# A selective scan whose C products are added in pairs on GpSimd before TensorE sums them

### What is the reference?

```python
def step(h, inp):
    dt_t, B_t, C_t, x_t = inp
    h = h * jnp.exp(dt_t[..., None] * A) + (dt_t * x_t)[..., None] * B_t[:, None, :]
    return (h, jnp.einsum('nds,ns->nd', h, C_t))
...
y = ys.transpose(1, 0, 2) + xc * D
y = y * jax.nn.silu(z)
return y @ out_proj_W.T
```

### What does the change do?

The ring `hs` grows from five to six tiles. Outside steps 38 to 69 of an image (the stretch of the 5x5 taps) and outside the last two steps of a unit, GpSimd follows the product of each odd step with an in-place addition: the tile of the even step before it takes up that of the odd step. TensorE then sums the pair's tile alone, three steps after the odd step, in place of two sums. The other steps are summed one by one, two steps later, as before. The waits on `scan_y` count sums in place of steps. The six 96 x 96 tiles of block 3 (`cT` to `gw`) move into the shared work tile, into words that block 0 uses at another time.

```diff
-        NH = 5
+        NH = 6
         hs = sb("hs", [128, NH, DT_T, HALF])
...
+        cT, m2T, lg, lg2, at, gw = (at_work(4352 + C * k, C, C) for k in range(6))
...
+        Y_LAG, PAIR_LAG = 2, 3
...
-        def scan_pe_y(pe, n):
-
-            i, hf, s = step_of(n)
-            pe.wait_ge(S("scan_hc"), n + 1)
-            if s == 0 and n:
+        ALONE = range(38, 70)
+
+        def paired(n):
+
+            return n % DS < DS - 2 and n not in ALONE
+
+        sums = {}
+        summed = {}
+        for n in range(STEPS):
+            if not paired(n):
+                sums.setdefault(n + Y_LAG, []).append((n,))
+            elif n % 2:
+                sums.setdefault(n + PAIR_LAG, []).append((n - 1, n))
+        for m in sorted(sums):
+            for steps in sums[m]:
+                count = max(summed.values(), default=0) + 1
+                for n in steps:
+                    summed[n] = count
+        pairs_at = {n: 1 + sum(paired(m) for m in range(1, n, 2)) for n in range(1, STEPS, 2) if paired(n)}
+
+        def scan_pe_y(pe, steps):
+
+            n = steps[0]
+            if len(steps) == 2:
+                pe.wait_ge(S("scan_pair"), pairs_at[steps[1]])
+            else:
+                pe.wait_ge(S("scan_hc"), n + 1)
+            if n % DS == 0 and n:
                 pe.wait_ge(S("scan_y_left"), n // DS)
             for t in range(DT_T):
-                ins = nc.tensor.matmul(PY[:, t, :], ident[:], hs[:, n % NH, t, :], start=(s == 0), stop=(s == DS - 1))
+                ins = nc.tensor.matmul(PY[:, t, :], ident[:], hs[:, n % NH, t, :], start=(n % DS == 0), stop=(steps[-1] % DS == DS - 1))
             ins.then_inc(S("scan_y"), 1)
...
             if n >= NH:
-                dve.wait_ge(S("scan_y"), n - NH + 1)
+                dve.wait_ge(S("scan_y"), summed[n - NH])
...
             nc.gpsimd.tensor_tensor(hs[:, n % NH], hs[:, n % NH],
                                     cc[:, q % NC, n % PER].unsqueeze(1).broadcast_to([128, DT_T, HALF]), ALU.mult).then_inc(S("scan_hc"), 1)
+            if n in pairs_at:
+                pool.wait_ge(S("scan_hc"), n + 1)
+                nc.gpsimd.tensor_tensor(hs[:, (n - 1) % NH], hs[:, (n - 1) % NH], hs[:, n % NH], ALU.add).then_inc(S("scan_pair"), 1)
...
-            dve.wait_ge(S("scan_y"), DS * (k + 1))
+            dve.wait_ge(S("scan_y"), summed[DS * (k + 1) - 1])
...
-        Y_LAG, SKIP_LAG, GATE_LAG, OUT_LAG, KEEP_LAG = 2, 3, 3, 4, 5
+        SKIP_LAG, GATE_LAG, OUT_LAG, KEEP_LAG = 3, 3, 4, 5
...
-                if 0 <= n - Y_LAG < STEPS:
-                    scan_pe_y(pe, n - Y_LAG)
+                for steps in sums.get(n, []):
+                    scan_pe_y(pe, steps)
```

More of the change, by code:

```diff
@@ L160, in conv_stack_kernel @@
         s3 = sb("s3", [C, 10])
[L161 to L166, removed]
         def col(name):
```

### What does the profiler show before the change?

How to read it: one execution, slowest core, us unless ns; L and a number is a source line. 1 busy time by engine, 2 the same in 40 slices (tenths; PEclk the granted TensorE clock), 3 DMA queues, 4 the chain that set the end, 5 groups by cost and what they waited for, 6 DMA issues and landing times. The chain is left out here.

```text
span 17449.9 us, 148892 instructions
## 1 busy us (share of the span) xinstructions
PE 13544.6 (78%) x45110; PEld 5743.3 (33%) x45110; DVE 13762.1 (79%) x16228; ACT 9153.4 (52%) x14169; POOL 10810.3 (62%) x6179
## 2 busy tenths in 40 slices
PE   6777787777787777887777877778877778777786
PEld 3333333333333333333333333333333333333332
DVE  4888877888877888778877788887788777888875
ACT  4555555555555555555555555555555555555553
POOL 3666655666656666556666566665566665666655
PEclk8888888888888888888888888888888888888887
DMA  1121111212111211112121112111121211121111
GB/s 51 61 68 64 65 62 57 69 63 69 63 61 61 69 63 63 63 57 69 63 68 62 61 61 68 64 63 63 59 68 64 68 62 61 62 67 64 63 64 47
DMA packets 393264, 1100.01 MB, mean 63 GB/s; under 512 B 59507, under 2 KB 116597, under 8 KB 392231
## 3 DMA queue, kind: packets, MB, share of 16 engines
q1 hardware_dynamic: 392361, 1089.18, 19.2%
HBM read 930.35 MB, written 46.33 MB: 56 GB/s over the span
## 5 line engine op out<-in xcount | busy, mean ns | idle before, releaser
L813 POOL TENSOR_TENSOR hs<-hs,cc 128x1024 f32<-128x1024 f32 x3072 | 7285.0, 2372 | 3359.1 <-DVE hs L800 3234.3
L760 PE MATMUL PY<-hs,ident 128*128 128x512 f32 x12288 | 7072.1, 706 | 623.5 <-POOL hs L813 518.5
L777 ACT ACTIVATE da<-dt,neg_a 128x512 f32<-128x512 f32 x6144 | 4198.8, 715 | 5281.2 <-DVE hs L800 4431.4
L760 PEld LDWEIGHTS PY<-hs,ident 128*128 128x128 f32 x12288 | 2649.5, 222 | 3593.1 <-issue 2547.7
L787 DVE TENSOR_TENSOR PD<-u,PBB 128x512 f32<-128x512 f32 x3072 | 2125.9, 692 | 1128.1 <-PE PBB L750 952.7
L750 PE MATMUL PBB<-bc_s,sel 96*128 96x512 bf16 x3072 | 1305.5, 427 | 1665.3 <-DVE hs L800 1456.2
L788 DVE TENSOR_TENSOR PBB<-u,PBB 128x512 f32<-128x512 f32 x3072 | 2113.4, 688 | 0.0
L809 POOL COPY carry<-hs 128x2 f32<-128x2 f32 x1536 | 339.0, 221 | 2798.6 <-DVE hs L800 2798.6
L800 DVE TENSOR_TENSOR_SCAN hs<-da,carry,PD 128x512 f32<-128x512 f32 x1536 | 1955.3, 1273 | 2.9
L800 DVE TENSOR_TENSOR_SCAN hs<-da,carry,PBB 128x512 f32<-128x512 f32 x1536 | 1924.8, 1253 | 0.0
L800 DVE TENSOR_TENSOR_SCAN hs<-da,PD 128x512 f32<-128x512 f32 x1536 | 1860.3, 1211 | 3.7 <-ACT da L777 0.7
(11 more groups left out here) (214 smaller groups left out, 16652.8 us busy)
## 6 DMA issues: line engine op xcount, KB each, us to landing
cc<-c_rows SPq DMA_DIRECT2D x1536, 512.0 KB, 3.7
work<-f_rows SPq DMA_DIRECT2D x396, 256.0 KB, 4.0
work<-xp SPq DMA_DIRECT2D x396, 54.0 KB, 1.9
f_rows<-work SPq DMA_DIRECT2D x33, 416.0 KB
st<-xn SPq DMA_DIRECT2D x99, 128.0 KB, 2.4
x_back<-x_kept SPq DMA_DIRECT2D x33, 384.0 KB, 4.4
f_rows<-work SPq DMA_DIRECT2D x33, 384.0 KB
sq<-zc SPq DMA_DIRECT2D x396, 32.0 KB, 1.9
```

Source lines behind the costliest of these rows:

```text
L760: ins = nc.tensor.matmul(PY[:, t, :], ident[:], hs[:, n % NH, t, :], start=(s == 0), stop=(s == DS - 1))
L777: nc.scalar.activation(da[:, n % NS, t, :], dt[:, t, half(hf)], ACT.Exp, scale=neg_a[:, t, s:s + 1]) \
L813: nc.gpsimd.tensor_tensor(hs[:, n % NH], hs[:, n % NH], cc[:, q % NC, n % PER].unsqueeze(1).broadcast_to([128, DT_T, HALF]), ALU.mult).the ...
```

### How long did it take before?

| | us |
|---|---|
| median of 3 | 17446.56 (17444.44 to 17450.31) |
| the profiled execution, own time | 17451.69 |
| its span | 17449.9 |
| VectorE (DVE) busy | 13762.1 (79%) |
| TensorE (PE) busy | 13544.6 (78%) |
| GpSimd (POOL) busy | 10810.3 (62%) |
| ScalarE (ACT) busy | 9153.4 (52%) |

### What was predicted before the run?

VectorE was taken to set the pace in most of the image, with TensorE holding it up in three slices. Some 10 us won less GpSimd's cost, net 9 us an image, about 290 us over 32 images, gave 17160 us, range 16920 to 17420.

### Did it help?

The edit cost 2.5% of the run time.

| | before | after |
|---|---|---|
| median, us | 17445.5 (17429.79 to 17450.31) | 17893.63 (17877.41 to 17916.02) |
| ratio, 95% interval | | 1.0254 (1.0242 to 1.0267) |
| span of the profiled execution | 17449.9 | 17914.2 |
| TensorE's mean granted clock | 0.857 | 0.797 |

The kernel became 448 us slower, 14 us for each of the 32 images.

A forecast was written before the change was run, and what follows sets the result against it.

The forecast's parts named there:

- The step that failed first: VectorE's waits early in the image, for the broadcast into PBB and the scores: some 10 of 36 us an image won.
- 64 us an image as freed: State scan on TensorE: 28 of 96 sums an image go, at 2.30 us each, 2060 us in all.
- The second step that failed: GpSimd's additions ahead of the next unit's dt and u: may cost 1 us at the three unit ends with pairs.
- the sum: Whole kernel: gain of some 10 us an image less GpSimd's cost, net 9 us, about 290 us over 32 images.
- as priced: State scan on GpSimd: 28 additions an image at 2.37 us each, 66 us an image.
- The strongest way to a slower end: GpSimd late at unit and image ends, about 10 us an image; TensorE's clock lower, nothing won: about 17750 us; slower 0.14.
- The slice with a clock of 0.59: One slice of the image, cited for TensorE, with gaps, being granted less clock.
- VectorE was said to set the pace in most of the image: Most of the image: VectorE sets the pace, 21.94 of 22.2 us busy in one slice, and nothing is won.

### Why the kernel became slower, and where the prediction was wrong

The prediction said about 290 us faster: 10 us an image won by VectorE because TensorE has less to do, and 1 us lost to GpSimd's 2100 us of additions, which would fit into its idle time. The kernel became 448 us slower, 14 us an image. The loss has two halves that add up: the additions alone, with TensorE's sums untouched, cost 222 us (17672 us); TensorE's side alone, without any addition, cost 217 us (17667 us). The larger ring and the moved tiles cost nothing (ratio 0.9999). By size, the moved slot of the pairs' sums cost 173 us, the last addition of an image 103, the other additions 119, and 44 us remain on TensorE even with the sums in their old slots.

**The main cause on TensorE's side is when the sums run.** The change moved a pair's sum to the slot three steps after the odd step, one step later than the odd step's own sum stood before. With half the sums of the pairs and nothing added, moving that slot back by one step took the time from 17667 to 17499 us, at the same mean clock (0.797 and 0.798); with each run set against its own runs of the kernel before, that is 173 us. With the additions in place the slot was not moved back. In a second test all 96 sums of an image were kept, but both of a pair put into that slot: 18200 us, from the later place and the bunching together. TensorE takes its matmuls in the order of the table of slots, and between the sums stand the broadcast for VectorE's next step and the chains of the other blocks. At the end of a unit the later sum of the last pair shares its slot with the sum of the step behind it. Timelines of step 17 of an image show it (start us, us): first before the change, then with half the sums in the old slots, then in the moved ones.

```profile
2440.73 0.69 DVE L787 TENSOR_TENSOR PD<-u,PBB 128x512 f32<-128x512 f32 x1
...
2441.09 1.14 PE L428 MATMUL PA<-ident,work 128*96 128x128 f32 x8
...
2442.27 1.01 ACT L488 COPY work<-PA 96x1024 f32<-96x1024 f32 x1 [0.81 <-PE PA L428]
```

```profile
2451.91 0.69 DVE L806 TENSOR_TENSOR PD<-u,PBB 128x512 f32<-128x512 f32 x1
...
2451.97 1.04 PE L423 MATMUL PA<-ident,work 128*96 128x128 f32 x8
```

```profile
2468.31 3.05 PE L779 MATMUL PY<-hs,ident 128*128 128x512 f32 x5
...
2468.80 0.70 DVE L806 TENSOR_TENSOR PD<-u,PBB 128x512 f32<-128x512 f32 x1
...
2471.20 1.04 PE L423 MATMUL PA<-ident,work 128*96 128x128 f32 x8
2472.27 1.01 ACT L483 COPY work<-PA 96x1024 f32<-96x1024 f32 x1 [2.75 <-PE PA L423]
```

The attention's transposes start 0.36 us after VectorE's first product of that step before the change (2441.09 against 2440.73), 0.06 us after it in the old slots, and 2.40 us after it with the moved slot (2471.20 against 2468.80), behind sums. The normalization that hangs on them then holds up VectorE: its waits there are 14.3 us in total before, 14.5 us with the old slots, and 42.7 us with the moved one. Before, and with the moved slot:

```profile
DVE work L359 <- ACT PA L353: 14.3, 1, 14.3
```

```profile
DVE work L354 <- ACT PA L348: 42.7, 33, 13.2
```

How late each run is against the kernel before can be read step by step, from the start of VectorE's first scan of a step, counted from step 0 of its image (means of 26 images). At step 14 the old slots are 2.7 us late and the moved ones 2.6; at step 28 it is 1.8 and 6.0, and at the end of the image 3.3 and 6.8. So the slot's cost arises between steps 14 and 28, and this wait is only one part of it.

The slot also changes which matmuls meet the low clock. With the moved slot TensorE was idle for 3.44 us ahead of four matmuls of the attention's q, and they took 3.73 us at a granted clock of 0.50; with a sum ahead of them, in the old slot, they took 2.09 us at 0.90. The page "TensorE: Matmul & The Clock Gate" of the Trainium skill, section "What's actually happening", names the two states of the clock, 1.2 GHz for an idle TensorE and 2.4 GHz for a busy one; the granted clock of 0.50 after the idle stretch agrees. Most of this delay is gained back at once (the moved slot is 2.6 us late at step 8 and 0.7 at step 9), so it shows what the slot does to the clock, and not what the slot cost.

**The step that failed first: that less work on TensorE is worth 10 us an image.** Even with every remaining sum in its old slot, 28 sums an image fewer gave no gain: 17499 us, 0.2% slower than before. TensorE's mean granted clock fell from 0.857 to 0.798, and its other work grew from 6472 to 7433 us, which took back 961 of the 1694 us that the sums freed; one projection took 835 ns a matmul in place of 640, with TensorE idle ahead of it for 100.5 us in place of 0.8. The prediction counted 64 us an image as freed and took the rest of TensorE's work, and the moved slot, as costing nothing. The fallen mean clock is not the whole story: at equal mean clock the two slots gave 17667 and 17499 us, and with the lost work given back as filler, in other slots than before, the clock rose to 0.841 and the kernel slowed to 18159 us, the filler's own cost included. What the missing sums gain and what the lower clock costs within the last 44 us was not separated.

**The second step that failed: that the additions cost about 1 us an image, at three unit ends.** They cost 7 us an image (222 / 32), in two ways that the sum did not have.

- One addition of 28 costs nearly half of it. Without the addition of steps 92 and 93, the additions alone took 17566 us in place of 17672; set against the kernel before, 103 us or 3.2 us an image less. At the end of an image GpSimd works without a gap, VectorE has finished its states, and everything behind waits: VectorE's wait for the last sums was 9.83 us with that addition and 6.30 us without it.
- The remaining 119 us (ratio 1.0060) are lost in the first 26 steps of an image (4.2 us late at step 26, by the same starts, and 3.8 at the image's end), and go with a growth of VectorE's own busy time by 169 us (13762 to 13931 us), part of which other waits give back. An operation on 96x1 values that read two operands from SBUF took 0.21 us before; it took 1.27 us when an addition was running, and ended with it. The scans, which read one operand from PSUM, stayed at 1.21 us. The page "SBUF — State Buffer" of the Trainium skill, section "SBUF: two separate sides", says that a VectorE operation with two SBUF inputs and a GpSimd operation that reads SBUF share a port pair, which the one that starts first holds for its whole instruction while the other waits; the trace agrees with the 1.27 us. That these collisions make the whole of the 119 us was not tried by itself. Late deliveries by GpSimd can be a part: VectorE's waits for the next unit's u rose from 92.1 to 165.2 us in total in that run, while those for the chain ahead of it fell from 474.3 to 397.6 us.

**What was right.** The additions took 2.38 us each, as priced, and GpSimd had room on average (62 to 72% busy). The strongest way to a slower end had been named as GpSimd's late deliveries, 10 us an image, and a lower clock by which nothing is won, at 17750 us. The late delivery at the image's end was real, and the clock did fall, to 0.797. But TensorE's side did not come out at nothing: it cost 7 us an image. The moved slot, the largest single term (173 us), and the collisions with VectorE were in neither the sum nor the rival. Two readings behind the sum were loose. The slice with a clock of 0.59 was to show a TensorE with gaps, and the profile has it busy for all of its 22.20 us. VectorE was said to set the pace in most of the image, and it is busy for over 20 of 22.2 us in 8 of its 24 slices.

### What carries over to other kernels?

In a kernel where the engines' queues are hand-paced, the slot of an instruction can be worth more than the instruction: moving the same sums by a step or two, bunched in pairs, cost 4%, and deleting 28 of 96 of them gained nothing. Work given to an engine with idle time is free only where that engine is idle: look for the stretch where it is last in the chain (here one addition of 28 cost 103 of 222 us), and for operations of its neighbour that it blocks. When work is taken from TensorE, compare the busy time of the rest of its work, not only of what was taken.

### What did the runs show of the hardware?

- A VectorE operation on 96x1 values lasted 1.27 us in place of 0.21 us beside a GpSimd addition of 2.34 us, while scans of 1.21 us were not lengthened.
- TensorE with 28 of 96 sums an image fewer, in unchanged slots, had a mean granted clock of 0.798 in place of 0.857, and the busy time of its other matmuls rose from 6472 to 7433 us.
- Four matmuls of 96x512 took 3.73 us at a granted clock of 0.50 after TensorE had been idle for 3.44 us, and 2.09 us at 0.90 with a sum ahead of them.
